# A 2048-token attention: 32-row score tiles, two loads per head, and value sums ahead of both score units

**Profiler page.** One profiled execution on the slowest core, in us unless ns is written; L12 is line 12 of the kernel. 1 busy time (PEld: TensorE's weight loads), 2 busy tenths in 40 slices (PEclk: granted clock), 3 DMA queues, 4 the chain that ended last, 5 costly groups with the idle time before them and its releaser, 6 DMA issues.

```text
span 692.8 us, 11586 instructions; the slowest of 8 cores (681.1 to 692.8 us)
## 1 busy us (share of the span) xinstructions
PE 639.6 (92%) x4524; PEld 230.5 (33%) x4524; DVE 265.9 (38%) x838; ACT 539.0 (78%) x636; POOL 20.4 (3%) x23
## 2 busy tenths in 40 slices
PE   0669999999999999999999999999999999979966
PEld 0243323232333222323332223333223344455443
DVE  6821011001184343217431223842222487477462
ACT  2426599999999989999999999999999743313423
POOL 6110000000000000000000000000000000000200
PEclk9975599999999999999999999999999999999997
DMA  7443035322111212122112112112112000000000
GB/s 227 145 150 92 24 87 163 89 82 58 60 49 50 77 48 61 48 51 67 48 48 68 49 52 65 48 51 66 50 49 67 3 2 1 1 1 1 0 5 8
DMA packets 17533, 39.99 MB, mean 58 GB/s; under 512 B 3880, under 2 KB 6312, under 8 KB 16832
## 3 DMA queue, kind: packets, MB, share of 16 engines
q1 hardware_dynamic: 17184, 38.90, 19.0%
q10 hardware_dynamic: 288, 0.26, 0.1%
HBM read 34.36 MB, written 4.78 MB: 56 GB/s over the span
## 4 chain that ended last, share of the span: by engine, by line
PE 79%; DVE 10%; ACT 3%; DMA 3%; issue 3%; SPq 1%; DVEq 0%
PE banks L623 36%; PE banks L603 26%; PE banks L660 2%; ACT ring L1090 2%; PE banks L631 2%; DMA q_parts<-O 1%; PE banks L481 1%; PE banks L870 1%; DVE stats L1225 1%; DVE XF L1602 1%; PE banks L731 1%; PE banks L652 1%; DMA ident<-in_ident 1%; PE banks L723 1%; PE banks L733 1%
## 5 line engine op out<-in xcount | busy, mean ns | idle before, releaser
L1090 ACT ACTIVATE ring<-banks 128x1024 f32<-128x1024 f32 x512 | 473.9, 1110 | 18.7 <-PE banks L603 17.4
L623 PE MATMUL banks<-ring,VAUG 128*32 128x512 f32 x2048 | 280.9, 621 | 0.2 <-ACT ring L1090 0.2
L603 PE MATMUL banks<-head_q,head_k 34*128 34x512 f32 x1024 | 206.9, 472 | 6.0 <-issue 5.0
L603 PEld LDWEIGHTS banks<-head_q,head_k 34*128 34x128 f32 x1024 | 87.0, 189 | 199.1 <-ACT ring L1090 179.4
L1493 DVE COPY acc_sb<-banks 128x512 f32<-128x512 f32 x24 | 16.6, 690 | 144.5 <-PE banks L623 144.4
L623 PEld LDWEIGHTS banks<-ring,VAUG 128*32 128x32 f32 x2048 | 40.8, 109 | 84.4 <-issue 71.2
L1363 DVE TENSOR_REDUCE group_max<-banks 128x1 f32<-128x512 f32 x36 | 24.9, 692 | 71.5 <-PE banks L660 71.5
L1496 DVE TENSOR_REDUCE added<-banks 128x108 f32<-128x432 f32 (+1 forms) x24 | 13.4, 558 | 76.7 <-PE banks L631 76.7
L1110 ACT ACTIVATE ring<-banks 128x640 f32<-128x640 f32 x32 | 20.8, 701 | 22.2 <-PE banks L724 22.2
L481 PE MATMUL banks<-QP,ident 128*128 128x512 bf16 x94 | 23.6, 410 | 3.1 <-issue 3.1
L1012 ACT ACTIVATE dev<-spread 128x4 f32<-128x4 f32 (+2 forms) x10 | 2.0, 203 | 27.3 <-DVE spread L1235 17.7
(11 more groups left out here) (285 smaller groups left out, 491.2 us busy)
## 6 DMA issues: line engine op xcount, KB each, us to landing
head_k<-k_parts SPq DMA_DIRECT2D x128, 128.0 KB
head_q<-q_parts SPq DMA_DIRECT2D x128, 64.0 KB
ring<-in_table SPq DMA_DIRECT2D x1, 2048.0 KB, 13.3
head_q<-shift_dram SPq DMA_DIRECT2D x124, 4.0 KB
eT<-in_ew SPq DMA_DIRECT2D x4, 384.0 KB, 4.4
X<-in_x SPq DMA_DIRECT2D x4, 256.0 KB, 5.9
k_parts<-KP SPq DMA_DIRECT2D x1, 1024.0 KB, 6.4
k_parts<-XN SPq DMA_DIRECT2D x1, 1024.0 KB, 9.5
```

The lines of the kernel that those rows point to most:

```text
L603: last = T_.matmul(banks[:, 2 * (m % 3) + y, :], SK[b][rows_of, P * t:P * (t + 1)].bitcast(F32R), SQ[b][rows_of, :].bitcast(F32R), start=T ...
L623: last = T_.matmul(banks[32 * j:32 * (j + 1), 6 + r % 2, :], VAUG[:, 2 * s + j // 2 + C // 2 * (j % 2), h // RUN, START[k]:START[k] + 32], ...
L1090: A.activation(ring[:, u % RING, 2 * BANK * x_:2 * BANK * (x_ + 1)].rearrange("p (a n) -> p a n", a=2), banks[:, 2 * (m % 3):2 * (m % 3) + ...
```

**Starting point.**

| what | us |
|---|---|
| median of 3 executions | 696.95 (694.53 to 708.03) |
| profiled execution, its own time | 694.6 |
| its span, core 4 | 692.8 |
| spans of the eight cores | 681.1 to 692.8 |
| TensorE matmul busy, core 4 | 639.6 (92% of the span) |
| ScalarE busy, core 4 | 539.0 (78%) |
| VectorE busy, core 4 | 265.9 (38%) |
| GpSimd busy, core 4 | 20.4 (3%) |
| first score matmul of the loop | at 52.67 |

**Computes.**

```python
# x: (1, 2048, 128); H = 16 heads of 8; scale = 128 ** -0.5
def _L0_attn_ref(x, Wq, Wk, Wv, rel_table, gamma, beta):
    ...
    q = split_heads(x @ Wq)
    k = split_heads(x @ Wk)
    v = split_heads(x @ Wv)
    attn = jnp.einsum('bhqd,bhkd->bhqk', q, k) * scale
    attn = jax.nn.softmax(attn, axis=-1)
    ...
    bias = rel_table[rel_index]
    ...
    attn = attn + bias[None]
    out = jnp.einsum('bhqk,bhkd->bhqd', attn, v)
    ...
...
x = x + _layernorm(_L0_attn_ref(_layernorm(x, axis=-1), ...), axis=-1)
x = x + _layernorm(_L0_ffn_ref(_layernorm(x, axis=-1), ...), axis=-1)
x = x + _layernorm(_L1_attn_ref(_layernorm(x, axis=-1), ...), axis=-1)
x = x + _layernorm(_L1_ffn_ref(_layernorm(x, axis=-1), ...), axis=-1)
```

**Patch.** The general case, in which the norm bound is too wide, keeps its 34-row units, now in a branch of its own with its own copy of the loop. In the case taken for these inputs no shift is subtracted: a matmul contracts 32 rows, and the four matmuls of a step use partitions 0, 32, 64 and 96, with the key quarters stored apart. One load brings the keys of a pass to all 128 partitions, another the queries, repeated four times. Keys and queries are stored to DRAM in quarters as they become ready; the later query quarters are stored behind the first loads. A step of the loop issues the value sums first, then anything slipped in, then both score units. The rows of shifts, their square root on ScalarE, their stores and loads, and two clearings on GpSimd are gone from this path.

```diff
 HALF = TOK // 2
+PARTS = P // ROWS
 SROW = ROWS
...
@@ -137,7 +138,6 @@
         SQ = [sb(f"head_q{b}", [P, BANK]) for b in range(2)]
         SK = [sb(f"head_k{b}", [P, HALF]) for b in range(2)]
         latent_q = sb("latent_q", [P, 2, H2, NT], BF16)
-        shift_rows = sb("shift_rows", [P, BANK])
         acc_sb = sb("acc_sb", [P, 2, BANK])
         added = sb("added", [P, GC, RUN * VA])
...
 
         q_parts = dram("q_parts", (H0, D0, 2, TOK), F32)
-        k_parts = dram("k_parts", (H0, 2, D0, TOK), F32)
+        k_parts = dram("k_parts", (H0, PARTS, 2, D0, BANK), F32)
         own_dram = dram("own_dram", (NT, E), F32)
...
-            sp.wait_ge(s_zero, 1)
-            low = shift_dram[:, 1]
-            sp.dma_start(bass.AP(low.tensor, low.offset, [[2 * TOK, H0], [TOK // 8, 8], [1, TOK // 8]]), SQ[0][:, 0:TOK // 8]).then_inc(s_shout, 16)
-
-            for k, dst in ((0, [k_parts[:, n] for n in range(2)]), (1, [q_parts[:, :, n] for n in range(2)])):
-                sp.wait_ge(s_main, NQ * (k + 1))
-                sp.dma_start(dst[0], main_part[k]).then_inc(s_scr, 16)
-                sp.wait_ge(s_low, NQ * (k + 1))
-                sp.dma_start(dst[1], low_part[k]).then_inc(s_scr, 16)
+            def store_parts(k, q, done):
+
+                at = slice(BANK * q, BANK * (q + 1))
+                for n, (part, ready) in enumerate(((main_part[k], s_main), (low_part[k], s_low))):
+                    sp.wait_ge(ready, NQ * k + q + 1)
+                    sp.dma_start(q_parts[:, :, n, at] if k else k_parts[:, q, n], part[:, at]).then_inc(done, 16)
+
+            for q in range(NQ):
+                store_parts(0, q, s_scr)
+            store_parts(1, 0, s_scr)
 
             def query_rows(h, first, n):
 
                 qh = q_parts[h]
                 return bass.AP(qh.tensor, qh.offset + first, [[0, 2], [TOK, 2 * D0], [1, n]])
 
-            def key_rows(h, first, n):
-
-                kh = k_parts[h]
-                return bass.AP(kh.tensor, kh.offset + first, [[TOK, 2 * D0], [0, 2], [1, n]])
-
-            def load_rows(g, h, b, done):
+            def key_rows(h, y):
+
+                kh = k_parts[h, y]
+                return bass.AP(kh.tensor, kh.offset, [[BANK, 2 * D0], [0, 2], [1, BANK]])
+
+            def load_heads(i):
+
+                g, h = divmod(i, H0)
+                b = i % 2
+                kh, qh = k_parts[h], q_parts[h]
+                sp.dma_start(SK[b][:, 0:BANK], bass.AP(kh.tensor, kh.offset, [[BANK, PARTS * 2 * D0], [0, 2], [1, BANK]])).then_inc(f_load[b], 16)
+                sp.dma_start(SQ[b][:, :], bass.AP(qh.tensor, qh.offset + BANK * g, [[0, PARTS * 2], [TOK, 2 * D0], [1, BANK]])).then_inc(f_load[b], 16)
+
+            def load_general_heads(i):
+
+                g, h = divmod(i, H0)
+                b = i % 2
                 for y in range(2):
-                    sp.dma_start(SQ[b][64 * y:64 * y + ROWS, :], query_rows(h, BANK * g, BANK)).then_inc(done, 16)
-                    sp.dma_start(SK[b][64 * y:64 * y + ROWS, :], key_rows(h, HALF * y, HALF)).then_inc(done, 16)
-
-            def load_shift(g, h, b, done):
-                for y in range(2):
-                    sp.dma_start(SQ[b][64 * y + SROW:64 * y + KR, :], shift_dram[h, :, BANK * g:BANK * (g + 1)]).then_inc(done, 16)
-
-            sp.wait_ge(s_minus, 1)
-            sp.wait_ge(s_shout, 16)
-
-            sp.wait_ge(s_scr, 4 * 16)
-            for h in range(2):
-                load_rows(0, h, h, f_load[h])
-
-            sp.wait_ge(s_shift, 1)
-            for h in range(2):
-                for y in range(2):
-                    sp.dma_start(SQ[h][64 * y + SROW:64 * y + SROW + 1, :], shift_rows[h:h + 1, :]).then_inc(f_load[h], 16)
+                    sp.dma_start(SQ[b][64 * y:64 * y + ROWS, :], query_rows(h, BANK * g, BANK)).then_inc(w_load[b], 16)
+                    for n in range(2):
+                        sp.dma_start(SK[b][64 * y:64 * y + ROWS, BANK * n:BANK * (n + 1)], key_rows(h, 2 * y + n)).then_inc(w_load[b], 16)
+                    sp.dma_start(SQ[b][64 * y + SROW:64 * y + KR, :], shift_dram[h, :, BANK * g:BANK * (g + 1)]).then_inc(w_load[b], 16)
+
+            sp.wait_ge(s_scr, 10 * 16)
+            for i in range(2):
+                load_heads(i)
+            for q in range(1, NQ):
+                store_parts(1, q, s_rest)
 
...
             sp.wait_ge(s_wide, 1)
             too_wide = sp.value_load(wide[0:1, 0:1], min_val=0, max_val=1)
 
-            for g in range(NQ):
-                sp.dma_start(shift_dram[:, 0, BANK * g:BANK * (g + 1)], shift_rows[32 * g:32 * g + H0, :]).then_inc(s_shout, 16)
-            sp.wait_ge(s_shout, 16 * (1 + NQ))
+            def loop_loads(load):
+
+                for i in range(2, PASSES):
+                    if i == H0 + 8:
+
+                        sp.wait_ge(e_ready, 1)
+                        sp.dma_start(own_dram.rearrange("(r c) e -> r c e", c=GC), X[0:GRP, 0:GC, :]).then_inc(s_ownout, 16)
+                        sp.wait_ge(s_ownout, 16)
+                        sp.dma_start(XO[:, :, :], own_dram.rearrange("(t p) e -> p t e", p=P)).then_inc(s_own, 16)
+                    if i == H0:
+
+                        sp.wait_ge(s_rest, 16 * 2 * (NQ - 1))
+                    if i == 2:
+
+                        for dst, src in ((W1q, fc1_q), (W2q, fc2_q.rearrange("(f p) n -> p f n", p=P)),
...
+                    sp.wait_ge(f_st, 2 * STEPS * (i - 1))
+                    load(i)
+
+                    if 4 <= i < 12:
+                        for n in range(2 * (i - 4), 2 * (i - 4) + 2):
+                            sp.dma_start(*weights[n]).then_inc(s_w, 16)
+
             with sp.If(too_wide):
...
+                sp.wait_ge(s_minus, 1)
+                for i in range(2):
+                    load_general_heads(i)
+                loop_loads(load_general_heads)
+            with sp.Else():
+                loop_loads(load_heads)
...
             def scores(m):
                 u, x_ = divmod(m, 2)
                 i, s = divmod(u, STEPS)
                 b = i % 2
                 if s == 0 and x_ == 0:
-                    pe.wait_ge(f_load[b], 96 * (i // 2 + 1))
+                    pe.wait_ge(f_load[b], 32 * (i // 2 + 1))
+                if m >= 3:
+
+                    pe.wait_ge(f_p, m - 2)
+                for y in range(2):
+                    rows_of = slice(ROWS * (2 * x_ + y), ROWS * (2 * x_ + y + 1))
+                    last = T_.matmul(banks[:, 2 * (m % 3) + y, :], SK[b][rows_of, P * s:P * (s + 1)].bitcast(F32R), SQ[b][rows_of, :].bitcast(F32R),
+                                     start=True, stop=True)
+                last.then_inc(f_st, 1)
+
...
-            def values(u):
+            def values(u, tile_of):
                 i, s = divmod(u, STEPS)
                 h, r = i % H0, run_of(i)
                 k = h % RUN
...
                 for j in range(4):
-                    last = T_.matmul(banks[32 * j:32 * (j + 1), 6 + r % 2, :], VAUG[:, 2 * s + j // 2 + C // 2 * (j % 2), h // RUN, START[k]:START[k] + 32],
+                    last = T_.matmul(banks[32 * j:32 * (j + 1), 6 + r % 2, :], VAUG[:, tile_of(s, j), h // RUN, START[k]:START[k] + 32],
                                      ring[:, u % RING, BANK * j:BANK * (j + 1)], start=(s == 0 and k == 0), stop=(s == STEPS - 1 and ends_run(i)))
                 last.then_inc(f_pv, 1)
...
-            for m in range(4):
-                scores(m)
-            for u in range(STEPS * PASSES + 1):
-                i, s = divmod(u, STEPS)
-                if u >= 1:
-                    scores_if(2 * u + 2)
-                    values(u - 1)
-                if u in BIAS_STEPS:
-                    bias_step(1 + BIAS_STEPS.index(u))
-                if 1 <= i < PASSES and s == 2 and ends_run(i - 1):
-                    turn_sum(run_of(i - 1))
-                r = run_of(i)
-                step = u - STEPS * (i - i % H0 % RUN)
-                if step in carried.get(r, {}):
-                    number, item = carried[r][step]
-                    if number == 0:
-                        pe.wait_ge(s_w, WEIGHT_LOADS * 16)
-
-                    pe.wait_ge(f_done, r)
-                    pe.wait_ge(e_taken, number)
-                    latent_product(number, item, CARRY_BANK(r))
-                if u >= 1:
-                    scores_if(2 * u + 3)
-            turn_sum(RUNS * NQ - 1)
...
+            def main_loop(scores, tile_of):
+
+                def scores_of(m):
+                    if m < 2 * STEPS * PASSES:
+                        scores(m)
+
+                for m in range(4):
+                    scores_of(m)
+                for u in range(STEPS * PASSES + 1):
+                    i, s = divmod(u, STEPS)
+                    if u >= 1:
+                        values(u - 1, tile_of)
+                    if u in BIAS_STEPS:
+                        bias_step(1 + BIAS_STEPS.index(u))
+                    if 1 <= i < PASSES and s == 2 and ends_run(i - 1):
```

(108 more changed lines are left out.)

**After the run.** Slower: a run takes 0.81% more time than it did.

| | before | after |
|---|---|---|
| median of 10 executions, us | 696.57 (687.14 to 708.03) | 700.12 (697.51 to 701.1) |
| span of the slowest core, profiled execution, us | 692.8 (core 4) | 698.5 (core 0) |
| spans of all cores, us | 681.1 to 692.8 | 695.2 to 698.5 |
| first score matmul on that core, us | 52.67 | 51.35 |

The changed kernel is slower: the ratio is 1.0081, with a 95% interval of 1.0043 to 1.0119. Some executions of a kernel fall in a slower state of the chip; the ratios here leave them out, and so they are not quite the quotients of the medians. The spread of the cores has changed too.

What follows compares the result with a forecast made beforehand. The prediction took ScalarE's exponentials to bound the kernel through the loop. It summed -6 (half-clock start), -2 (earlier loop) and +3.5 (slipped-in products) to about -4.5 us, giving 692 us, range 681 to 708.

Steps and rivals of the forecast that it cites:

- a start worth 8 us: Before and early in the loop: 6 us from cheaper steps at half clock plus 2 us from an earlier loop start.
- ScalarE bounds the loop, so a faster TensorE wins only waits: In the loop: 512 exponentials keep ScalarE busy 473.9 us; a faster TensorE wins back at most 18.7 us of idle time.
- The half-clock start is worth 6 us: Loop start, TensorE at half clock: four overlapping score matmuls save 0.5 us a step, 6 us over the dozen steps.
- The loop begins 2 us earlier: Before the first scores at 52.67 us: shift rows no longer stand ahead, winning 2 us of 4.98 us idle time.
- Slipped-in products cost 3 to 4 us more: In the loop: each of some 50 slipped-in products now delays both score units, 3 to 4 us more in all.
- The strongest way to slower: a short lead in plain steps, 0.1 us each: Steps with nothing slipped in: too short a lead loses 0.1 us in each of 256, 26 us, giving about 718 us.
- Larger loads stay hidden: Loads of keys and queries for the loop: the two larger loads stay hidden, with no time counted for them.

**Why the prediction was wrong.**

The main cause of the outcome: in the changed kernel the products slipped into the loop (turnings of sums and parts of the next layer) stand behind the value sums and ahead of both score units, and ScalarE, which sets the pace, runs out of scores behind them. The changed kernel took 700.12 us; with the old order of issue put back alone (one score unit ahead of the value sums) it took 681.59 us, and with only the slipped-in products moved behind the score units 680.62 us. The kernel before, given the new order alone, went from 695.82 to 712.43 us.

I had forecast 692 us, 4.5 us faster, as the sum of a start worth 8 us and slipped-in products costing 3.5 us; the median became 3.6 us slower (ratio 1.0081). The start gave about 12 us on the slowest core and the order took about 16. The two misses pull against each other, so it is luck that the forecast lies only 8 us off. Point by point:

- **ScalarE bounds the loop, so a faster TensorE wins only waits.** Right. In the changed kernel TensorE's value sums wait 65.1 us for ScalarE, against 0.2 us before, and the time is no better for it.
- **The half-clock start is worth 6 us.** Right in direction, too small for the core that sets the time, and for more than the reason that I gave. By 100 us the slowest core before had come to its 34th exponential and the slowest core after to its 47th, since the clock was back at 60 us and not at about 89. That is 12 us, with the earlier start in it. I counted only a cheaper step at the same clock. The cheaper step is there: at half clock a step went from 3.01 us (value sums at 56.23 and 59.24 us) to 2.60 (54.17 and 56.77 us), 0.4 us where I had estimated 0.5. But a core whose clock was back at 60 us before the change too had come to its 46th exponential by 100 us, and beside it the change won next to nothing.
- **The loop begins 2 us earlier.** About right: 1.3 us from the slowest core before to the slowest after (51.35 for 52.67 us), 0.4 to 3.0 us core by core. The reading behind it was wrong in part: I took the wait before the first scores for issue (idle time for which the profile shows no wait) and the branch, but the chain of work that ended last puts 4.5 us of it (46.94 to 51.43 us) down to the transfer of the shift rows. That transfer is off the path now, and a wait put down to issue, 8.04 us on the slowest core, has taken its place.
- **Slipped-in products cost 3 to 4 us more.** This is the step that failed. I saw the mechanism and took its size by eye from one wait of 1.00 us that was there already. It cost about 16 us: from 100 to 500 us the changed kernel comes to 16 exponentials fewer than before, 15 us, and it loses another microsecond behind that. The size could have been worked out from rows before the change. With two units in hand ScalarE lasts 1.85 us; the value sums take 1.06 us and the scores about half a microsecond, which leaves 0.3 us. A product of 0.4 us or less just about fits, and the 40 of those stopped ScalarE for less than 0.1 us each or not at all. A turning of 0.66 us does not fit, nor do the larger products: between 100 and 550 us such products made ScalarE wait 34 times, where 7 did before. With 16 in place of 3.5 the forecast's sum comes out at +8 us, slower, and not at -4.5. It is the place and not the work that costs: with the same products behind the scores ScalarE waited 4.3 us for scores between 100 and 550 us, and 17.1 in the changed kernel.
- **The strongest way to slower: a short lead in plain steps, 0.1 us each.** Not what happened. Plain steps are 1.83 us long in the changed kernel (value sums 305.39 to 307.22 us), and the kernel with the products last has the same plain steps (299.34 to 301.17 us) and is 2.2% faster than the kernel before.
- **Larger loads stay hidden.** Right for the changed kernel, where TensorE waited for a load once in the loop, 0.7 us on the slowest core. With the old order put back they showed a little: on four of eight cores TensorE waited 1.3 to 1.9 us for a load at 92 to 100 us. Even so that kernel came to 0.9799 (0.9780 to 0.9819) of the time before.

Four tiles on four row groups do overlap: a step's four score matmuls took 0.73 us together before and 0.51 us after, at full clock. The Trainium skill, "TensorE: Matmul & The Clock Gate", section "Part 3: Packing small matmuls — row/col tiling", says that matmuls on different row groups run at once, and gives 3.07 times for four of them; the trace agrees that they overlap, while against the two groups that were in use already the gain is a factor of 1.4. Since ScalarE set the pace, faster score matmuls only added to the time in which TensorE waits for it; they could not make up for an order that hands ScalarE its scores later.

What stays open is why some cores ran at half clock for so long before the change. In the profiled execution with 34-row units one core kept it up to 89 us, two up to 71 and 72, and five had full clock back by 59 to 63. With the order alone changed five cores kept it up to 82 to 85 us. In the three kernels with 32-row units all 24 cores had full clock back by 61 us; one fell to half clock again at 70 us, for 3.4 us. Whether the units, the loads or the earlier start bring this was not taken apart.

**What to carry to other kernels.**

Where one engine bounds a loop and another feeds it, count for each step how much finished work the bounding engine has in hand at the moment that its release starts the feeder, and subtract all that the feeder issues ahead of the next piece. Filler work belongs behind the pieces that the bounding engine waits for, where the feeder would wait anyway: the same filler cost some 20 us in one place (1.0081 against 0.9781 of the time before) that it did not cost a few lines lower. And when a change holds two parts, price them apart: here the tiles and loads alone gave 2.0% less time and the order alone 2.4% more, and they met in one small number.

**What the hardware showed that was not expected.**

Cores of one execution of one program left the half clock at different times: before the change core 2 at about 60 us and core 4 at about 89, though TensorE was busy without a break from 60 to 89 us on core 4. Their last value sums stand 10.9 us apart (537.91 and 548.84 us), as do their spans of 681.9 and 692.8 us.

The half clock also came back inside the loop. Timeline of core 0 before the change:

```profile
93.11 1.06 PE L623 MATMUL banks<-ring,VAUG 128*32 128x512 f32 x8
...
97.14 0.75 PE L603 MATMUL banks<-head_q,head_k 34*128 34x512 f32 x2 [2.54 <-DMA head_q<-shift_dram]
97.82 1.94 PE L623 MATMUL banks<-ring,VAUG 128*32 128x512 f32 x8
```

TensorE waited 2.54 us for a load, and the value sums behind it take 1.94 us instead of 1.06; the granted clock is 0.50 up to 107.5 us. Cores 3 and 7 went the same way (waits of 1.58 and 0.90 us, half clock up to 112.0 and 105.8 us), and so the other three slow cores of that execution lost part of their time in the loop. Four cores of the changed kernel with the old order did so too, for 3.4 to 6.8 us. A wait did not always bring it: on core 1 before the change one of 1.3 us passed at full clock.

TensorE started the 32-row loop late. Timeline of the changed kernel, core 0:

```profile
43.37 0.49 ACT L1089 ACTIVATE BT<-banks 128x384 f32<-128x384 f32 x1 [3.33 <-PE banks L568]
...
51.35 1.22 PE L585 MATMUL banks<-head_q,head_k 32*128 32x512 f32 x6 [8.04 <-issue]
```

The last thing that the loop waits for by the program and the profile, L1089, is over at 43.86 us, yet the first score starts at 51.35, with 8.04 us of idle time that no semaphore explains (5.20 to 7.07 us on the other cores). The DMA queue shows the same: the flag is written at 35.79 us and the first issue inside its branch comes at 41.71. Before, the transfer of the shift rows ran over that time. The Trainium skill, "Runtime: NRT & Kernel Launch", section "Instruction fetch mechanics", says that a taken branch whose target is not at hand has to fetch its code first; the trace agrees with that, but no kernel with the branch laid out otherwise was run, so it is not shown.
